# Moving two clears of a sum buffer from GpSimd to ScalarE and VectorE in a four-layer graph network

## The chip, the cores and the metric

The kernel runs on one core of a Trainium2 chip. The metric is the device time of one execution in microseconds; lower is better. All times in this document are microseconds (us) unless they are called ns.

## What is computed

A network of four graph layers with a layer norm in front of each and a residual sum behind each, on 3125 nodes of 256 features and 50000 edges:

```
edge_index = jnp.stack([src, dst])
h = jnp.maximum(_layernorm(x, axis=-1), 0.0)
x = x + _L0_gnn_ref(h, edge_index, ...)                  # sums of h[src] by dst, two products
h = jnp.maximum(_layernorm(x, axis=-1), 0.0)
x = x + _L1_gnn_ref(h, src, dst, edge_weight, edge_weight_n2, ...)   # sums in both directions, gates
h = jnp.maximum(_layernorm(x, axis=-1), 0.0)
x = x + _L2_gnn_ref(h, src, dst, edge_weight, ...)       # sums of h[dst] by src, two products
h = jnp.maximum(_layernorm(x, axis=-1), 0.0)
x = x + _L3_gnn_ref(h, ..., edge_index, 16)              # edge network with 512 hidden features
```

The sums over edges are what the change touches. In each of them the rows of h that the edges name are gathered, weighted, and added up per node.

## The kernel before

The nodes lie in 25 blocks of 128. The kernel first sorts the 50000 edges by their end node, with TensorE, VectorE and ScalarE (`sort`, `place_edges`, `take_order`); in this part GpSimd scatters 290 columns of edge records to memory (`scatter`, L803), and later, behind the first sum pass, another 110 ("late scatters").

Then come four sum passes over the sorted edges. A pass takes the edges in 196 groups of 256. For each group ScalarE copies two columns of row numbers to a small buffer (`stage_group`, L1034), GpSimd issues two indirect gathers of 128 rows each (`gather_pair`, L827, two instructions for a group, 391 in a pass), TensorE multiplies the gathered rows by a one-hot matrix that VectorE has made (L2084), and VectorE adds the result to the node block's sums (`add_pair`, L1484). Three passes are narrow (rows of 256 features: the first, the second and the fourth); the third is wide (512 features, L853). The gathered rows lie in a ring of seven groups (`RING_G`): a group's slot is staged again only when TensorE is done with the group that was in it. SyncE passes on each landing (`relay`). The gathers read `table`, the rows of h in memory, which SyncE stores from SBUF in six pieces as ScalarE makes them (`store_table`, L671 and L673); GpSimd waits for all of them (`table_ready`).

Each engine has one queue, in program order. The narrow passes' sums, `agg_flat[0]`, are 128 partitions x 6450 columns of f32 in SBUF. They share that space with the sort's scratch, so they are cleared behind the sort (first clear) and, because the second pass uses them again, behind the first layer's last reading of them (second clear). Before, both clears are `clear(0)` on GpSimd (L870): the first between the early scatters and the first pass's gathers (L885), the second among the late scatters, ahead of the last ten (L899). VectorE waits on the semaphore `sums_clear` ahead of each pass's additions (L1653, L1677).

Around the first clear, VectorE ends `place_edges` and waits for TensorE to finish the sort's products; then `take_order` copies the result (L1610), ScalarE turns the index columns (L1113), and behind that stages the first seven groups (`stage_first(0)`). Around the second, VectorE and ScalarE make the layer norm, ScalarE stages the first seven groups of the second pass (`stage_first(1)`), both copy the transposed rows (`take_transposes(1)`), VectorE takes the statistics of a batch norm (`node_stats`, L1682) and makes the first one-hot matrices (`pass_start(1)`), ScalarE normalizes 14 tiles (L1132), and then stages the rest (`stage_rest(1)`).

Of the kernel before, what the change touches and what calls it, by code (L numbers as in the profile page):

```python
# [12 lines left out]
P = 128  # L13
# [5 lines left out]
NB = -(-N // P)  # L19
# [23 lines left out]
S = D + 2  # L43
LN_EPS = 1e-5
SC = 10
# [13 lines left out]
LATE = EC - HALVES * SC  # L59
# [12 lines left out]
UNITS = NB  # L72
FULL_T = 3
STORE2 = 2
FOLD_AT = 8
RING_W = 6
WITS = GROUPS // RING_W
# [16 lines left out]
def cols(n):  # L94
    return slice(n * W, n * W + width(n))
# [33 lines left out]
def gnn_kernel(nc, a, out):  # L129
    f32, bf16, f16, i32 = mybir.dt.float32, mybir.dt.bfloat16, mybir.dt.float16, mybir.dt.int32  # L130
    f32r = mybir.dt.float32r
    ALU, ACT, AX = mybir.AluOpType, mybir.ActivationFunctionType, mybir.AxisListType
# [11 lines left out]
    with ctx:  # L144
# [21 lines left out]
        agg_flat = [acc[:, o * NB * S:(o + 1) * NB * S] for o in range(2)]  # L166
# [48 lines left out]
        ones = sb("ones", [P, P], f32)  # L215
# [234 lines left out]
        sums_clear = sem("sums_clear")  # L450
# [12 lines left out]
        rdeg_ready = sem("rdeg_ready")  # L463
# [68 lines left out]
        def wait_filled(eng, stage, k):  # L532
            b, c = jobs[stage][k]
            eng.wait_ge(filled[b], c)
            return ps[b]
# [5 lines left out]
        def bank(stage, k):  # L541
            return jobs[stage][k][0]
# [33 lines left out]
        def _(sp):  # L576
# [120 lines left out]
            weight(W2e, "L3_gnn_W2", w_loaded[3])  # L697
            for t0 in range(0, NB, STORE2):
                t1 = min(t0 + STORE2, NB)
                sp.wait_ge(normed, 2 * NB + t1)  # L700
# [54 lines left out]
        def _(pool):  # L755
# [110 lines left out]
            def table_ready(layer):  # L866
                pool.wait_ge(tab_written, 16 * (NB // GROUP + 1) * (layer + 1))

            def clear(which):
                nc.gpsimd.memset(agg_flat[which], 0.0).then_inc(sums_clear, 1)  # L870

            def all_filled(st):
                b, c = jobs[st][-1]
                pool.wait_ge(filled[b], c)
# [7 lines left out]
                    h = PRE_H + m  # L882
                    scatter_half((i, h // STB + 1, h), h % STB)
            pool.wait_ge(order_ready, 2)
            clear(0)  # L885
            table_ready(0)
            gathers(0, table, rowsbuf)

# [2 lines left out]
            for k in range(LATE):  # L891
                col = HALVES * SC + k
                pool.wait_ge(sc_done[col % SPLIT], 16 * (col // SPLIT))
                pool.sem_inc(stages_begun, 1)
                scatter(col, late_slot[:, k:k + 1], late_rec[:, k, :])
                if k == LATE - SC - 1:
                    all_filled("back0")
                    pool.wait_ge(rdeg_ready, 1)
                    clear(0)  # L899

            table_ready(1)
            gathers(1, table, rowsbuf)
# [62 lines left out]
        def _(act):  # L965
# [57 lines left out]
            def take_transposes(layer):  # L1023
                for g in range(len(TG)):
                    take_transpose(layer, g)
# [83 lines left out]
                    weigh(i * COLS + k, k // RING, k % RING)  # L1109


            src = wait_filled(act, "turn_i0", 0)
            nc.scalar.copy(idx_t.rearrange("p t h n -> p (t h n)"), src[0:HALF_U, :]).then_inc(emptied[bank("turn_i0", 0)], 1)  # L1113
            act.wait_ge(rec0_ready, 1)
            stage_first(0)
            take_transposes(0)
# [8 lines left out]
            norm_rows(1)  # L1125
            stage_first(1)
            take_transposes(1)

            bn_deviation(3, 2)
            for f in range(2):  # L1130
                for n in range(NT):
                    nc.scalar.activation(TT[:, f, cols(n)], TT[:, f, cols(n)], ACT.Identity, bias=bC[:, f:f + 1],  # L1132
                                         scale=bA[:, f:f + 1]).then_inc(act_ready, 1)
# [134 lines left out]
        def _(dve):  # L1268
# [8 lines left out]
            V = nc.vector  # L1277
# [235 lines left out]
            def pass_start(n):  # L1513

                copy_lw(n * ITERS, n)
                for j in range(LEAD):
                    make_hot(n * ITERS, j, PASSES[n][1])
# [87 lines left out]
                                       middle, None, ALU.add)  # L1605

            def take_order():
                dve.wait_ge(placed, 1)
                p = [ps[k][:, 0:CHUNKS] for k in range(PARTS)]
                V.tensor_copy(recs[0][:, :, 3], p[0]).then_inc(idx_ready, 1)  # L1610
                make_sel(0)
                V.tensor_scalar(recs[0][:, :, 0], p[0], float(MID), None, ALU.add)
                link(V.tensor_scalar(code_i, p[1], -1.0, None, ALU.add))
                link(V.tensor_scalar(nib_i, code_i, 4, None, ALU.arith_shift_right))
                V.tensor_scalar(recs[0][:, :, 1], nib_i, 1.0, None, ALU.add)
                take_index(0, 3, float(MID)).then_inc(emptied[bank("pick_i0", 0)], 1)
                wait_emptied(dve, "pick_i0", 0)
                dve.sem_inc(rec0_ready, 1)
                V.tensor_scalar(word_i, p[3], 2048.0, None, ALU.add)
                link(V.tensor_scalar(nib_i, code_i, 15, 12, ALU.bitwise_and, ALU.logical_shift_left))  # L1620
                V.tensor_copy(recs[0][:, :, 2], p[2])
                link(V.tensor_tensor(word_i, word_i, nib_i, ALU.bitwise_or))
                link(V.tensor_tensor(weight_i, weight_i, word_i, ALU.bitwise_or))
# [26 lines left out]


            take_transposes(0)
            dve.wait_ge(sums_clear, 1)  # L1653

            sum_pass(0)
            gin_input("z0", eps_col[0], "up0", 4)
# [5 lines left out]
            for n in range(NT):  # L1662
                for f in range(2):
                    k = n * 2 + f
# [9 lines left out]

            take_transposes(1)

            dve.wait_ge(sums_clear, 2)  # L1677

            def node_stats(f):

                for n in range(NT):
                    last = V.bn_stats(bst[:, f, n, :], TT[:, f, cols(n)])  # L1682
                link(last)

            node_stats(0)
            node_stats(1)
            pass_start(1)
            bn_scale(3, 2, "L1_gnn_gamma", "L1_gnn_beta")

# [131 lines left out]
                ln_scale(n, slice(own.start, own.stop))  # L1821

            take_transposes(2)
            dve.wait_ge(sums_clear, 4)
            sum_pass(3)
            for t in range(NB - 8, NB):
                wait_emptied(dve, "own2", t)
# [57 lines left out]
                    V.tensor_tensor(pf[t % PFS][0:r, :], src[0:r, :], b1bc[0:r, :],  # L1885
                                    ALU.add).then_inc(emptied[bank("p3", t)], 1)

            dve.wait_ge(sums_clear, 8)

            def join(I, g):  # L1890

# [531 lines left out]
```

## Time and profile before

| what | value |
|---|---|
| time, median of 3 runs | 3456.37 us (3456.29 to 3459.37) |
| profiled execution, its own time | 3450.46 us |
| its span (first to last instruction) | 3448.7 us |
| mean granted TensorE clock in it | 0.888 |
| busy: TensorE | 2791.2 us (81%) |
| busy: VectorE | 2150.5 us (62%) |
| busy: ScalarE | 1125.7 us (33%) |
| busy: GpSimd | 2387.1 us (69%) |

The profiled execution is one run; its time is the span and 1.76 us around it, and it lies 5.91 us under the median of the timed runs. Busy shares are means over stages with different limits, so the rows further down are taken stage by stage. GpSimd's busy time is mostly the issuing of indirect transfers; the transfers themselves run on other hardware.

### The profile page before, as it was taken

What the parts mean: (1) busy time and instruction counts of PE and PEld (TensorE: products, weight loads), DVE (VectorE), ACT (ScalarE), POOL (GpSimd) and SP (SyncE); (2) the same over time, 40 slices, a digit from 0 to 9 for tenths busy, and PEclk for the clock granted to TensorE, in tenths of its full rate; (3) what the DMA queues carried; (4) which work ended last, traced back from release to release, by engine and by line L of the source; (5) the groups of instructions that cost most, each with busy time, mean ns of one, the idle gap of its engine ahead of it and who ended that gap; (6) DMA issues with size and microseconds to landing.
All of it is one profiled execution on the core that took longest, in us unless ns stands there. A gap on an engine that the chain in (4) does not pass through costs nothing.

```text
span 3448.7 us, 54967 instructions
## 1 busy us (share of the span) xinstructions
PE 2791.2 (81%) x11378; PEld 1786.6 (52%) x11379; DVE 2150.5 (62%) x6455; ACT 1125.7 (33%) x3022; POOL 2387.1 (69%) x2462
## 2 busy tenths in 40 slices
PE   4899966666795778878999887666668999999999
PEld 2444444444443454444333335444444479999998
DVE  7999943443346555556777655444444588888884
ACT  1899900000134000000000004000003567777772
POOL 4777777777777777777777776777772066666662
PEclk6999977777797889989999998777779999999999
DMA  4000033333205344446777773333331357777774
GB/s 150 2 2 2 2 96 104 104 104 105 82 2 168 106 115 125 127 125 186 208 208 209 207 207 99 104 104 103 103 104 34 116 158 210 218 210 214 214 212 142
DMA packets 184287, 438.90 MB, mean 127 GB/s; under 512 B 53892, under 2 KB 78591, under 8 KB 184201
## 3 DMA queue, kind: packets, MB, share of 16 engines
q0 software_dynamic: 135568, 372.32, 37.8%
q1 hardware_dynamic: 48633, 65.55, 5.8%
q8 instruction: 40, 0.66, 0.1%
q14 instruction: 46, 0.38, 0.0%
HBM read 403.39 MB, written 34.24 MB: 127 GB/s over the span
## 4 chain that ended last, share of the span: by engine, by line
PE 45%; issue 17%; DVE 13%; POOL 11%; DMA 10%; ACT 2%; DVEq 1%; ACTq 0%; POOLq 0%; SPq 0%
PE psum L2084 14%; PE psum L2365 11%; POOL acc L827 7%; PE psum L2105 7%; PE psum L2353 6%; DMA acc<-table,stg_idx 6%; DMA H<-gtable,stg_idx 3%; DVE H L1592 3%; DVE H L1593 2%; POOL recs L803 2%; DVE H L1590 2%; POOL H L853 1%; PE psum L2124 1%; PE psum L2393 1%; PE psum L2321 1%
## 5 line engine op out<-in xcount | busy, mean ns | idle before, releaser
L827 POOL DMA_INDIRECT acc<-table,stg_idx x1170 | 1120.3, 958 | 362.3 <-issue 325.9
L2084 PE MATMUL psum<-acc,oh 128*128 x2600 | 899.8, 495 | 456.0 <-DVE oh L1473 107.0
L2084 PEld LDWEIGHTS psum<-acc,oh 128*128 128x128 f32 x2600 | 596.2, 245 | 756.6 <-issue 663.9
L1034 ACT CAST stg_idx<-rec 128x2 int32 (+1 forms) x784 | 149.4, 193 | 1776.9 <-PE psum L2084 1315.4
L1484 DVE TENSOR_TENSOR acc<-acc,psum 128x257 f32 (+1 forms) x660 | 278.8, 422 | 648.5 <-PE psum L2084 633.2
L947 POOL DMA_INDIRECT TT<-qtable,stg_row x440 | 421.9, 959 | 199.8 <-issue 163.8
L1475 DVE TENSOR_SCALAR oh<-iota,stg_lw 128x128 f32<-128x128 f32 x1320 | 405.4, 365 | 92.7 <-issue 91.5
L853 POOL DMA_INDIRECT H<-gtable,stg_idx x391 | 374.6, 958 | 119.2 <-issue 98.1
L2105 PE MATMUL psum<-H,oh 128*128 x880 | 406.9, 604 | 42.4 <-SPq L640 32.3
L2365 PEld LDWEIGHTS psum<-oh,TT 128*128 128x128 f32 x3520 | 426.3, 191 | 19.2
L2365 PE MATMUL psum<-oh,TT 128*128 128x128 f32 x3520 | 427.7, 275 | 0.0
L803 POOL DMA_INDIRECT recs<-acc,sst_idx x290 | 300.7, 1037 | 121.2 <-issue 84.7
L2173 PE MATMUL psum<-H 125*128 125x440 bf16 x1600 | 314.7, 351 | 14.5 <-ACT H L987 13.1
L1896 DVE TENSOR_TENSOR TT<-TT,psum 128x1024 f32<-128x1024 f32 x220 | 268.4, 1220 | 80.8 <-DMA TT<-qtable,stg_row 29.1
L2105 PEld LDWEIGHTS psum<-H,oh 128*128 128x128 f32 x880 | 158.4, 189 | 281.8 <-issue 280.9
L1237 ACT ACTIVATE TT<-TT 128x1024 f32<-128x1024 f32 x220 | 233.2, 1060 | 161.5 <-DVE TT L1896 156.2
L2353 PE MATMUL psum<-PT,ohT 128*128 x880 | 258.3, 415 | 12.3 <-issue 11.4
L2173 PEld LDWEIGHTS psum<-H 125*128 125x128 f16 (+1 forms) x1600 | 142.3, 98 | 187.2 <-issue 76.5
L1903 DVE TENSOR_TENSOR H<-H,psum 128x512 f32 x220 | 150.8, 685 | 35.0 <-PE psum L2365 33.8
L1492 DVE TENSOR_TENSOR H<-H,psum 128x256 f32 x220 | 92.3, 420 | 128.0 <-PE psum L2105 126.6
L2353 PEld LDWEIGHTS psum<-PT,ohT 128*128 128x128 f32 x880 | 150.4, 191 | 33.8 <-issue 15.7
L987 ACT ACTIVATE H<-H 125x128 f16<-125x128 bf16 x400 | 154.3, 386 | 0.0
(269 smaller groups left out, 3091.4 us busy)
## 6 DMA issues: line engine op xcount, KB each, us to landing
acc<-table,stg_idx POOLq DMA_INDIRECT x1173, 2.8
TT<-loc_dram SPq DMA_DIRECT2D x22, 320.0 KB, 4.8
TT<-qtable,stg_row POOLq DMA_INDIRECT x440
Wm<-loc_dram SPq DMA_DIRECT2D x22, 320.0 KB, 4.8
H<-gtable,stg_idx POOLq DMA_INDIRECT x391, 3.7
gtable<-H SPq DMA_DIRECT2D x24, 256.0 KB, 2.1
qtable<-H SPq DMA_DIRECT2D x24, 256.0 KB, 2.1
table<-H SPq DMA_DIRECT2D x8, 640.0 KB
```

The source lines that it names most:

```text
L803: pool.indirect_dma_start(out=recs_dram[k], out_offset=bass.IndirectOffsetOnAxis(ap=index, axis=0), in_=rec, in_offset=None).then_inc(sc_d ...
L827: pool.indirect_dma_start(out=dst[:, c, 0:D], out_offset=None, in_=src, in_offset=bass.IndirectOffsetOnAxis(ap=stg_idx[:, c:c + 1], axis=0 ...
L853: pool.indirect_dma_start(out=ring_rows[0:r, c, :], out_offset=None, in_=gtable, in_offset=bass.IndirectOffsetOnAxis(ap=stg_idx[0:r, c:c + ...
L947: pool.indirect_dma_start(out=hbuf[:, c, :], out_offset=None, in_=qtable, in_offset=bass.IndirectOffsetOnAxis(ap=stg_row[:, q * CH_IT + c: ...
L1475: last = V.tensor_scalar(oh[:, c, :], iota1[:, :], stg_lw[:, c, 0:1], stg_lw[:, c, wcol:wcol + 1], ALU.is_equal, ALU.mult)
L1484: V.tensor_tensor(at, at, sum_bank(j)[:, 0:w], ALU.add).then_inc(added, 1)
L1896: V.tensor_tensor(t, t, spread_banks(g), ALU.add).then_inc(joined, 1)
L2084: last = mm(sum_bank(j)[:, 0:w], oh[:, 2 * j + k, :], rows_flat[:, ds(start[j] + k * S, w)], start=(k == 0), stop=(k == 1))
L2105: last = mm(sum_bank(j)[:, 0:w], oh[:, 2 * j + h, :], rows_in[:, ds(start[j] + h * step, w)], start=(h == 0), stop=(h == 1))
L2173: last = mm(ps[k][:, 0:CHUNKS], ring[:, c, :], hi_ring[:, c, :], start=False, stop=False)
L2353: last = mm(dst[:, k, :], ohT[:, 2 * j + k, :], PTf[:, ds(block0 * (2 * HID // P) + part * HID, HID)], start=(part == 0), stop=(part == 1))
L2365: last = mm(hidden_bank(g)[:, k * P:(k + 1) * P], hbuf[:, c, k * P:(k + 1) * P], oh[:, c, :], start=(c == 2 * j), stop=(c == 2 * j + 1))
```

## The change

The two clears leave GpSimd's queue. The first is split: VectorE clears columns 0 to 3000 at the start of `take_order`, ScalarE columns 3000 to 6450 behind the copy of the index columns. The second is done by ScalarE alone, behind `take_transposes(1)`. ScalarE clears with an activation that reads one column of ones, repeated, with a scale of zero. GpSimd no longer waits for the end of the first layer in the middle of the late scatters. VectorE's wait for the second clear goes from ahead of `node_stats` to behind it; the counts that later waits ask for rise by one.

```
+CLEAR0 = 3000
...
-            def clear(which):
-                nc.gpsimd.memset(agg_flat[which], 0.0).then_inc(sums_clear, 1)
-
...
             pool.wait_ge(order_ready, 2)
-            clear(0)
             table_ready(0)
             gathers(0, table, rowsbuf)
...
                 scatter(col, late_slot[:, k:k + 1], late_rec[:, k, :])
-                if k == LATE - SC - 1:
-                    all_filled("back0")
-                    pool.wait_ge(rdeg_ready, 1)
-                    clear(0)
...
+            def clear_sums(first, end):
+
+                nc.scalar.activation(agg_flat[0][:, first:end], ones[:, 0:1].to_broadcast([P, end - first]), ACT.Copy,
+                                     scale=0.0).then_inc(sums_clear, 1)
+
             src = wait_filled(act, "turn_i0", 0)
             nc.scalar.copy(idx_t.rearrange("p t h n -> p (t h n)"), src[0:HALF_U, :]).then_inc(emptied[bank("turn_i0", 0)], 1)
+            clear_sums(CLEAR0, NB * S)
             act.wait_ge(rec0_ready, 1)
             stage_first(0)
...
             stage_first(1)
             take_transposes(1)
+            clear_sums(0, NB * S)
...
             def take_order():
+                V.memset(agg_flat[0][:, 0:CLEAR0], 0.0).then_inc(sums_clear, 1)
                 dve.wait_ge(placed, 1)
...
             take_transposes(0)
-            dve.wait_ge(sums_clear, 1)
+            dve.wait_ge(sums_clear, 2)
...
             take_transposes(1)
 
-            dve.wait_ge(sums_clear, 2)
-
...
             node_stats(0)
             node_stats(1)
+            dve.wait_ge(sums_clear, 3)
             pass_start(1)
...
-            dve.wait_ge(sums_clear, 4)
+            dve.wait_ge(sums_clear, 5)
...
-            dve.wait_ge(sums_clear, 8)
+            dve.wait_ge(sums_clear, 9)
```

## Rows read from the trace of the kernel before

**Rows 1.** Busy time by stretch: from:to, length, each engine's busy time (instructions), clock, DMA.

```profile
436.00:929.00 493.00, 327.31 (x889) 212.92 (x888) 198.63 (x704) 37.92 (x193) 373.68 (x393) 0.74 0.36 104
1076.00:1569.00 493.00, 363.84 (x1166) 231.01 (x1166) 273.78 (x867) 46.16 (x206) 374.15 (x391) 0.88 0.42 125
```

**Rows 2.** GpSimd's groups: first pass, late scatters, early scatters, third pass.

```profile
L827 POOL DMA_INDIRECT acc<-table,stg_idx x390 | 372.3, 955 | 118.7 <-issue 112.6 <-ACT stg_idx L1034 6.1
L803 POOL DMA_INDIRECT recs<-acc x110 | 106.4, 967 | 34.9 <-issue 32.2 <-DMA recs<-acc 2.7
...
L803 POOL DMA_INDIRECT recs<-acc,sst_idx x290 | 300.7, 1037 | 121.2 <-issue 84.7
...
L853 POOL DMA_INDIRECT H<-gtable,stg_idx x391 | 374.6, 958 | 119.2 <-issue 98.1
```

**Rows 3.** GpSimd in order of time, first clear: start, length, instruction, idle before.

```profile
430.82 5.50 POOL L870 MEMSET acc<- 128x6450 f32 x1
436.48 0.99 POOL L827 DMA_INDIRECT acc<-table,stg_idx  x1 [0.16 <-issue]
...
454.20 0.95 POOL L827 DMA_INDIRECT acc<-table,stg_idx  x1 [0.30 <-issue]
```

**Rows 4.** GpSimd in order of time, second clear.

```profile
1057.24 5.50 POOL L870 MEMSET acc<- 128x6450 f32 x1
1062.91 0.97 POOL L803 DMA_INDIRECT recs<-acc  x1 [0.17 <-issue]
...
1075.63 0.98 POOL L827 DMA_INDIRECT acc<-table,stg_idx  x1 [0.30 <-issue]
...
1093.34 0.95 POOL L827 DMA_INDIRECT acc<-table,stg_idx  x1 [0.30 <-ACT stg_idx L1034]
```

**Rows 5.** ScalarE in order of time, around both clears.

```profile
425.19 0.58 ACT L1113 COPY H<-psum 110x512 f32<-110x512 f32 x1 [3.54 <-PE psum L2018]
428.99 0.76 ACT L1034 CAST stg_idx<-rec 128x2 int32<-128x2 f32 x7 [3.22 <-DVEq L1618]
...
443.12 0.19 ACT L1034 CAST stg_idx<-rec 128x2 int32 x1 [4.26 <-PE psum L2084]
...
1064.99 3.09 ACT L1021 COPY TT<-psum 128x512 f32<-128x512 f32 x7
...
1080.39 9.21 ACT L1132 ACTIVATE TT<-TT,bC,bA 128x512 f32<-128x512 f32 x14 [0.82 <-DVE bC L1564]
1089.50 0.27 ACT L1034 CAST stg_idx<-rec 128x2 int32 x2
```

**Rows 6.** VectorE in order of time, around both clears.

```profile
420.77 0.32 DVE L1593 TENSOR_SCALAR H<-H 125x128 f16<-125x128 f16 x1
423.48 0.93 DVE L1610 COPY rec<-psum 128x440 f32<-128x440 f32 x1 [2.39 <-PE psum L2176]
...
1068.58 7.58 DVE L1682 BATCH_NORM_STATS2 bst<-TT 128x6 f32<-128x512 f32 x14
```

**Rows 7.** ScalarE's groups by shape: one instruction at two widths.

```profile
L1146 ACT ACTIVATE acc<-acc 128x1024 f32<-128x1024 f32 x6 | 6.3, 1045 | 13.8 <-DVE acc L1494 13.8
...
L1146 ACT ACTIVATE acc<-acc 128x256 f32<-128x256 f32 x1 | 0.4, 401 | 0.0
```

**Rows 8.** VectorE's groups by shape: short memsets and a long plain row.

```profile
L1633 DVE MEMSET TT<- 128x75 f32 x1 | 0.1, 121 | 0.0
...
L1632 DVE MEMSET epst<- 128x1 f32 x1 | 0.1, 59 | 1.2 <-PEq L2411 1.2
...
L1831 DVE TENSOR_TENSOR H<-H 128x1024 f32<-128x1024 f32 x1 | 1.2, 1219 | 0.0
```

**Rows 9.** TensorE in order of time: the first unit of the first pass.

```profile
441.83 1.13 PE L2084 MATMUL psum<-acc,oh 128*128 x4 [3.15 <-DVE oh L1473]
```

**Rows 10.** SyncE in order of time: the second pass's last table store.

```profile
1065.26 0.25 SPq L673 DMA_DIRECT2D table<-H  x1
```

**Rows 11.** The chain that ended last: the fourth pass's last table store.

```profile
2109.83 4.85 DMA table<-H
```

More of the change, by code:

```diff
@@ L74 @@
 STORE2 = 2
+CLEAR0 = 3000
 FOLD_AT = 8
@@ L867, in table_ready @@
                 pool.wait_ge(tab_written, 16 * (NB // GROUP + 1) * (layer + 1))
-            def clear(which):
-                nc.gpsimd.memset(agg_flat[which], 0.0).then_inc(sums_clear, 1)
             def all_filled(st):
@@ L884, in _ @@
             pool.wait_ge(order_ready, 2)
-            clear(0)
             table_ready(0)
@@ L895, in _ @@
                 scatter(col, late_slot[:, k:k + 1], late_rec[:, k, :])
[L896 to L899, printed above, removed]
             table_ready(1)
@@ L1109, in _, with clear_sums @@
                     weigh(i * COLS + k, k // RING, k % RING)
+            def clear_sums(first, end):
+                nc.scalar.activation(agg_flat[0][:, first:end], ones[:, 0:1].to_broadcast([P, end - first]), ACT.Copy,
+                                     scale=0.0).then_inc(sums_clear, 1)
             src = wait_filled(act, "turn_i0", 0)
             nc.scalar.copy(idx_t.rearrange("p t h n -> p (t h n)"), src[0:HALF_U, :]).then_inc(emptied[bank("turn_i0", 0)], 1)
+            clear_sums(CLEAR0, NB * S)
             act.wait_ge(rec0_ready, 1)
@@ L1127, in _ @@
             take_transposes(1)
+            clear_sums(0, NB * S)
             bn_deviation(3, 2)
@@ L1607, in take_order @@
             def take_order():
+                V.memset(agg_flat[0][:, 0:CLEAR0], 0.0).then_inc(sums_clear, 1)
                 dve.wait_ge(placed, 1)
@@ L1652, in _ @@
             take_transposes(0)
-            dve.wait_ge(sums_clear, 1)
+            dve.wait_ge(sums_clear, 2)
             sum_pass(0)
@@ L1675, in _ @@
             take_transposes(1)
-            dve.wait_ge(sums_clear, 2)
             def node_stats(f):
@@ L1686, in _ @@
             node_stats(1)
+            dve.wait_ge(sums_clear, 3)
             pass_start(1)
@@ L1823, in _ @@
             take_transposes(2)
-            dve.wait_ge(sums_clear, 4)
+            dve.wait_ge(sums_clear, 5)
             sum_pass(3)
@@ L1886, in _ @@
                                     ALU.add).then_inc(emptied[bank("p3", t)], 1)
-            dve.wait_ge(sums_clear, 8)
+            dve.wait_ge(sums_clear, 9)
             def join(I, g):
```

## The prediction

> **What bounds the kernel now.** Times are microseconds from the start of the profiled span, unless they are called ns. I read the busy time by stage first. In the first sum pass (436 to 929) TensorE is busy 327.31 of 493.00, at a mean clock of 0.74 of full speed, VectorE 198.63, ScalarE 37.92; in the second pass (1076 to 1569) no engine fills its stretch either [rows 1]. The groups of GpSimd's instructions say why. In the first pass it issues 390 gathers of 955 ns each, with 118.7 of idle time before them, nearly all of it "issue", about 0.30 for each: 372.3 + 118.7 = 491.0 of the 493, so the queue that issues gathers never rests. The 110 late scatters between the passes go at the same pace, 967 ns and some 0.30, and so do the third pass's 391 gathers (958 ns) [rows 2]; the second and the fourth pass repeat the pattern. In the four passes and between the first two, the end is set by GpSimd's row of issues, and any other work in that row costs its full length. Then the order of time on GpSimd: both clears stand in that row. The first runs from 430.82 for 5.50, and the first gather follows at 436.48 [rows 3]. The second starts at 1057.24, takes 5.50, and ten scatters and then the second pass's first gather (1075.63) come behind it [rows 4].
>
> **The change part by part.**
>
> *First clear off GpSimd.* Without it the first gather comes one issue gap (0.30) behind 430.82, at about 431.13 instead of 436.48: 5.35 earlier. It needs its first indices, which ScalarE copies from 428.99 on [rows 5]. In front of that copy ScalarE now gets 3450 columns. Its two rows of one instruction at 1024 and 256 columns (1045 and 401 ns) give 0.84 ns a column and 187 ns fixed [rows 7], so 3.08. It comes behind the copy that ends at 425.19 + 0.58 = 425.77 and fills ScalarE's wait of 3.22 up to 428.99 almost exactly [rows 5]: it ends at 428.9, at no cost. GpSimd looks for the first index at 430.8, so even a clear 1.5 longer would cost nothing; without that cover each microsecond is one lost.
>
> *VectorE's 3000 columns* start where place_edges ends, 420.77 + 0.32 = 421.09, in a wait of 2.39 that ends at 423.48 [rows 6]. No row has a long memset of VectorE. Its short ones (75 columns 121 ns, 1 column 59 ns) give 0.84 ns a column, hence 2.6; the slowest plain row, 1024 columns in 1219 ns, gives 3.6 [rows 8]; below, the wait itself is the floor, because a clear under 2.39 shows nowhere. I take 2.6: the copy at 423.48 moves by 0.2 (up to 1.2 at the other end). That moves the whole chain to the first indices, 428.99 to 429.2 (430.2), still ahead of 430.8. Cost nothing.
>
> *Does the first pass follow?* TensorE's first unit is at 441.83, after an idle time of 3.15, so it can be ready no sooner than 438.7 and was waiting since [rows 9]. It will start 0 to 3.1 earlier while the gathers start 5.35 earlier, so it runs up to 5.35 behind its data at first. The ring holds seven groups of two gathers; the fifteenth gather needs the first group's slot staged again. That was done at 443.12 + 0.19 = 443.31 [rows 5] and the fifteenth gather stood at 454.20 [rows 3], now at 448.85: 5.5 are left even if TensorE starts no earlier. TensorE is idle 165.7 of 493.00 in the pass [rows 1] and catches up. So the pass, the layer's matrix products, the late scatters and the layer norm behind it all end 5.35 earlier.
>
> *Second clear off GpSimd.* Told in the old times, the scatter at 1062.91 goes to 1057.24 + 0.30, again 5.35 earlier; ten scatters later the first gather could start at 1070.28 instead of 1075.63. It also needs the table's last store, issued at 1065.26 [rows 10]. In the later layer such a store was 4.85 on the way [rows 11]; by that it lands at 1070.1, and with the 0.9 or so to the gather this is 1071.0, a gain of 4.6.
>
> *But the ring fills again.* The fifteenth gather of this pass stood at 1093.34 [rows 4] and would now come at about 1088.0 (1088.8 by the store). It needs ScalarE to stage the first freed slot, and ScalarE does so only behind its 14 normalizations from 1080.39 for 9.21, at 1089.50 to 1089.64 for the first [rows 5]. These hang on VectorE's statistics and their finish, not on GpSimd, and do not move. So the fifteenth gather comes at 1089.64 plus some 0.18 of wake-up, 1089.82. The gain that lasts is 1093.34 - 1089.82 = 3.52; 1.8 of the clear come back as a wait of GpSimd.
>
> *Second clear on ScalarE.* 6450 columns at 0.84 and 0.19 are 5.6. Behind the transposes' copies, 1064.99 + 3.09 = 1068.08 [rows 5], it ends at 1073.7. VectorE now waits for it after the statistics that run from 1068.58 for 7.58, to 1076.16 [rows 6]: 2.5 to spare. ScalarE's next work waits for VectorE behind that. Cost nothing; a clear over 8.1 would delay pass_start, the normalizations and the staging by the excess. The moved waits and counts of sums_clear ask for the same writes and cost nothing.
>
> **The sum.** 5.35 + 3.52 = 8.87 less. The profiled execution took 3450.46 (span 3448.7), which makes 3441.6. The median of the runs is 3456.37, 5.91 above the profiled one; I set the difference against the median: 3456.37 - 8.87 = **3447.5**, or -0.26%. About 0.2% (6.9) is what a measurement of this kernel can tell from no change.
>
> A rule of the Trainium skill speaks against the VectorE part. The rows first: the 290 early scatters, beside a busy VectorE, take 1037 ns on average, the late ones 967 [rows 2]. The rule ("SBUF — State Buffer", section "Who interferes with whom"): VectorE in a two-port mode shuts GpSimd out of the shared port for a whole instruction, and GpSimd needs that port to write its descriptors; an instruction with at most one SBUF input outside those modes does not. The rows agree with a small interference of that sort, and none shows a long memset. By the milder half the sum stays 8.87; by the other it is that of the third rival.
>
> **The rivals.**
> - *The ring does not bind.* If staging comes sooner than I think, the second gain is 4.6 to 5.35 and the sum 9.9 to 10.7: 3445.7 to 3446.4. For it: the ring had 3.7 to spare here before (1093.34 less 1089.64). Against: that is less than 4.6. Chance 0.08.
> - *One gain is lost on the way.* Scatters wait for earlier scatters of their queue, and ten of them now run beside the table's stores; or TensorE, with its clock at 0.74, does not catch up in the first pass. If the first gather of the second pass comes 3.5 later than 1070.28 its gain is about 1.8, at 5.4 later nothing; if the first pass gains only TensorE's earlier start of up to 3.1, the sum is at most 6.6. Together 3.5 to 6.6: 3449.8 to 3452.9. Against: no engine but GpSimd is short of time in either place. Chance 0.14.
> - *VectorE's clear holds back the scatters.* GpSimd's scatters up to 430.82 are in its row. If a clear of 2.6 (up to 3.6) shuts them out for its length, the first gain is 2.75 (1.75) and the sum 6.3 (5.3): 3450.1 to 3451.1. Chance 0.10.
> - *Nothing arrives,* because the four passes turn out to end on TensorE's clock or the transfers: 3454 to 3458. Against: rows 2. Chance 0.07.
> - *Slower: ScalarE's clear is slow.* Its source is one column read over and over, which no ScalarE row shows. Its place is twice in front of staging. At p ns a column the first gain is 10.2 - 3.45p (p over 1.4), the second 11.6 - 6.45p (p over 1.25); their sum is zero at p = 2.2, and at 2.9 the kernel is 6.9 slower, 3463. The rows' 0.84 is far below. Chance 0.03.
>
> **How the numbers follow.** My forecast has 0.58. Its own range is 3446.5 to 3449 (a wake-up or a store late by one microsecond, and the 3 by which the runs shown differ). The range reaches over the first and third rival and most of the second: 3444.8 to 3452, which leaves out the rest of the second, the fourth and the fifth. Faster by over 0.2%: most of mine, all of the first rival and the fast edge of the third, 0.67. Within 0.2%: the second, most of the third, the fourth and the mild half of the fifth, 0.29. Slower: 0.04.
>
> **What would show it.** In the new profile GpSimd has no clear near 431 or in the late scatters; the first gather stands near 431.1; the first pass's gathers run without a gap and end 5.3 earlier; ScalarE's clears take 3.1 and 5.6, VectorE's about 2.6; VectorE does not wait for sums_clear. In the second pass the fifteenth gather waits about 1.8 for ScalarE's staging, and from there on everything is 8.9 earlier. A gap in the scatters at 421 to 424, a first gather of the second pass that waits for the table, a gap in the later gathers or ScalarE's clear at over 1.25 ns a column would make the prediction wrong.

## The result and the profile after

Over ten runs each on one chip, the changed kernel takes 3446.57 us (3442.76 to 3448.95) and the kernel before 3455.65 (3452.20 to 3459.37): 9.08 less, ratio 0.9974, 95% interval 0.9966 to 0.9982, which is 6.2 to 11.7 us. The forecast was 3447.5. Its profiled execution took 3442.76 with a span of 3441.0, 7.7 less than that of the profile before.

GpSimd in order of time after the change, around both places and in the second pass (answers to [rows 3] and [rows 4]; start, length, instruction, idle before):

```profile
428.98 0.97 POOL L804 DMA_INDIRECT recs<-acc,sst_idx  x1 [0.30 <-issue]
430.64 0.98 POOL L828 DMA_INDIRECT acc<-table,stg_idx  x1 [0.70 <-ACT stg_idx L1027]
...
448.28 0.95 POOL L828 DMA_INDIRECT acc<-table,stg_idx  x1 [0.30 <-issue]
...
921.56 0.91 POOL L843 DMA_INDIRECT acc<-table,stg_idx  x1 [0.30 <-issue]
922.77 1.02 POOL L804 DMA_INDIRECT recs<-acc  x1 [0.30 <-issue]
...
1063.06 0.96 POOL L804 DMA_INDIRECT recs<-acc  x1 [0.30 <-issue]
1064.49 0.98 POOL L828 DMA_INDIRECT acc<-table,stg_idx  x1 [0.46 <-issue]
...
1068.84 0.95 POOL L828 DMA_INDIRECT acc<-table,stg_idx  x1 [0.84 <-issue]
...
1083.36 0.99 POOL L828 DMA_INDIRECT acc<-table,stg_idx  x1 [0.99 <-ACT stg_idx L1027]
...
1210.76 0.95 POOL L828 DMA_INDIRECT acc<-table,stg_idx  x1 [1.63 <-ACT stg_idx L1027]
...
1559.82 0.90 POOL L843 DMA_INDIRECT acc<-table,stg_idx  x1 [0.30 <-issue]
```

No clear stands in the row any more. At three gathers the profile shows a wait for ScalarE's staging: the first of all, by 0.40 more than the usual 0.30, the fifteenth of the second pass (forecast), and one in the middle of that pass, at 1210.76 (not forecast; before, no gather of the pass waited so). The one at 1210.76 is the second gather of its pair: the program lets it wait for no staging of its own, and what holds it up is told with the runs b0 and a0.

VectorE, ScalarE and SyncE around the two places (answers to [rows 5], [rows 6] and [rows 10]), one fence for each engine:

```profile
420.88 2.56 DVE L1608 MEMSET acc<- 128x3000 f32 x1 [0.57 <-issue]
423.36 0.87 DVE L1611 COPY rec<-psum 128x440 f32<-128x440 f32 x1
...
1061.72 7.58 DVE L1681 BATCH_NORM_STATS2 bst<-TT 128x6 f32<-128x512 f32 x14
1069.33 0.18 DVE L1465 COPY stg_lw<-rec 128x30 f32<-128x30 f32 x1
```

```profile
425.00 0.58 ACT L1111 COPY H<-psum 110x512 f32<-110x512 f32 x1 [4.14 <-PE psum L2018]
425.49 3.08 ACT L1107 ACTIVATE acc<-ones 128x3450 f32<-128x3450 f32 x1
429.62 0.76 ACT L1027 CAST stg_idx<-rec 128x2 int32<-128x2 f32 x7 [1.05 <-DVEq L1619]
...
1058.11 3.09 ACT L1014 COPY TT<-psum 128x512 f32<-128x512 f32 x7
1061.09 5.58 ACT L1107 ACTIVATE acc<-ones 128x6450 f32<-128x6450 f32 x1
1072.17 0.29 ACT L1070 ACTIVATE bA<-bmv,epst 128x2 f32<-128x2 f32 x1 [5.50 <-DVE bmv L1557]
1073.29 9.21 ACT L1132 ACTIVATE TT<-TT,bC,bA 128x512 f32<-128x512 f32 x14 [0.82 <-DVE bC L1564]
1082.40 0.46 ACT L1027 CAST stg_idx<-rec 128x2 int32 x4
```

```profile
1058.37 0.25 SPq L674 DMA_DIRECT2D table<-H  x1
```

The clears take 2.56, 3.08 and 5.58. At the second place VectorE goes from its statistics to the next copy without a wait, and ScalarE has 5.50 of idle time behind the clear.

Four more of GpSimd's rows before the change, which the sums below need: the last early scatter, the first pass's last gather, the first late scatter, the second pass's last gather.

```profile
429.86 0.97 POOL L803 DMA_INDIRECT recs<-acc,sst_idx  x1 [0.30 <-ACT stg_idx L1034]
...
927.63 0.92 POOL L842 DMA_INDIRECT acc<-table,stg_idx  x1 [0.30 <-issue]
928.85 1.02 POOL L803 DMA_INDIRECT recs<-acc  x1 [0.30 <-issue]
...
1568.09 0.90 POOL L842 DMA_INDIRECT acc<-table,stg_idx  x1 [0.30 <-issue]
```

The ledger of the profiled pair, from these rows and [rows 3, 4, 10]: the last early scatter comes 0.88 earlier for reasons outside the change. From it to the first gather 1.66 instead of 6.62: 4.96 gained. The first pass and the step to the late scatters give 0.24. From the first late scatter to the last table store the layer's own chain took 135.60 instead of 136.41, 0.81, again no part of the change. From that store to the fifteenth gather 24.99 instead of 28.08: 3.09 gained. From there to the pass's last gather 476.46 instead of 474.75: 1.71 lost. That makes 8.27 at the end of the second pass, and 0.6 is lost over the rest of the kernel. What the change itself leaves at the end of the second pass is 4.96 + 0.24 + 3.09 - 1.71 = 6.6. That lies in the interval of the timed runs, and so does the forecast's 8.87; the time alone can't tell them apart.

### The profile page after: what moved, and what is told of

It is laid out like the page before. It is cut to its first block, busy times and chain, and to the rows that moved or that the text cites. A ratio compares the mean times of both kernels' runs of the same rounds, so it can differ in the third digit from the quotient of the medians.

```text
span 3441.0 us, 54968 instructions
## 1 busy us (share of the span) xinstructions
PE 2791.8 (81%) x11378; PEld 1787.4 (52%) x11379; DVE 2152.7 (63%) x6456; ACT 1133.7 (33%) x3024; POOL 2376.1 (69%) x2460
## 4 chain that ended last, share of the span: by engine, by line
PE 46%; issue 15%; POOL 10%; DMA 10%; DVE 4%; ACT 2%; DVEq 1%; ACTq 0%; POOLq 0%; SPq 0%
PE psum L2084 14%; PE psum L2365 11%; PE psum L2105 7%; POOL acc L828 6%; DMA acc<-table,stg_idx 6%; PE psum L2353 6%; DMA H<-gtable,stg_idx 3%; POOL recs L804 2%; PE psum L2321 2%; PE psum L2124 1%; PE psum L2393 1%; POOL H L854 1%; PE psum L2281 1%; DVE oh L1473 1%; DVE acc L1484 1%
```

## The experiments

All kernels run here carry one addition. The values from tables that waits compare with are checked to lie in their bounds, so the first two runs are the kernels before and after with that addition (the line numbers of the first-layer code move by a few). Each was timed in five rounds beside the kernel before, whose medians in the three groups were 3453.81, 3453.98 and 3454.15; an interval of 95% is 0.09% to either side, 3.1 us.

| kernel | median | ratio to the kernel before | first late scatter to last store | store to 15th gather | store to the pass's last gather |
|---|---|---|---|---|---|
| before, profiled | | | 136.41 | 28.08 | 502.83 |
| after, profiled | | 0.9974 | 135.60 | 24.99 | 501.45 |
| b0 | 3457.95 | 1.0014 | 137.69 | 27.75 | 504.91 |
| a0 | 3451.49 | 0.9992 | 136.56 | 25.00 | 504.80 |
| e1_first_only | 3452.35 | 0.9998 | 138.33 | 26.32 | 505.09 |
| e2_second_only | 3456.22 | 1.0009 | 137.28 | 25.00 | 504.60 |
| e3_norms_later | 3448.90 | 0.9984 | 137.96 | 24.53 | 503.18 |
| e8_fold_spaced | 3446.15 | 0.9978 | 138.15 | 25.00 | 500.53 |
| e9_both | 3445.30 | 0.9978 | 137.99 | 24.53 | 499.91 |
| e10_before_spaced | 3453.03 | 0.9998 | 136.81 | 27.76 | 502.31 |
| e4_clear_twice | 3452.18 | 0.9995 | 138.00 | 28.04 | 509.13 |
| e5_all_vector | 3454.10 | 1.0002 | 138.14 | 25.00 | 504.80 |
| e6_all_scalar | 3452.12 | 0.9994 | 137.22 | 24.99 | 505.08 |
| e11_best | 3446.97 | 0.9980 | 137.39 | 24.52 | 499.73 |

The last three columns come from the start times of GpSimd's and SyncE's instructions in each profile; the store is the second pass's last table store, the gathers are those of the second pass.

### The two kernels with the addition (b0, a0)

```
-                tab[:, ds(at, count)], engines=[eng], min_val=0, max_val=top,
-                skip_runtime_bounds_check_because="counted from the sorted edges")[1]
+                tab[:, ds(at, count)], engines=[eng], min_val=0, max_val=top)[1]
```

> The kernel before, with one addition that all the kernels of this study carry: each value that a wait on a semaphore takes from a table is checked to lie in its bounds (on TensorE and ScalarE, five and seven values at a time). Theory A (GpSimd's row of issues is the bound): the checks stand beside waits and cost under 2 us; 3454 to 3458, within 0.1% of the kernel without them. Rival: the checks delay TensorE's units where it has no slack (the weight products inside the second pass, the late layers): 3460 or more, and then all further runs are to be read against this one alone.

> The changed kernel with the same checks. Theory A: 7 to 9 us less than the run before it in this list. Its trace has the ring's wait of about 1.2 at the fifteenth gather of the second pass, and, if the stall of 1.3 near 1210 hangs on the ring having been left short there, that one again; if it came from one low stretch of TensorE's clock, it is absent or elsewhere.

The addition costs 4.1, more than the 2 expected, and the rival's place is where it shows. In the second pass, where TensorE makes the weight products between sum units (rounds 8 to 12), gathers of b0 wait 1.9 more than usual. The ring is what gives: its slack, the time from the end of ScalarE's copy into a slot to the gather that uses it, falls there to 2.93 before, 1.25 after, and 0.78 in both b0 and a0. About 0.8 is the least it can be, as the gathers that waited for staging show. The change is worth 6.46 in this pair, a little less than the 7 expected, with waits of 1.55, 1.69 and 0.98 over the usual near 1211, 1214 and 1236. So the unforecast wait recurs.

The wait of 1.69 near 1214, like the one of 1.33 near 1211 after the change, has a second part. Both stand at the second gather of the pass's 57th pair, whose first gather has already gone. GpSimd's queue takes up its waits ahead of gathers that it has still to issue, and the starts of its wait instructions show where it stops. After the change, around the 2nd and the 57th pair (count, length in ns, first and last start):

```profile
L826 POOLq EVENT_SEMAPHORE  x2: 17/17/17, 1065.0 to 1068.7; - x2
...
L826 POOLq EVENT_SEMAPHORE  x2: 17/17/17, 1207.0 to 1210.6; - x2
```

The wait for the 57th pair is passed when ScalarE's copy for it has ended at 1206.93. Then the queue takes up nothing until 1210.5, and the pair's second gather starts at 1210.76. Such a stop of 3.5 to 3.65 stands at the 2nd, 57th, 108th and 159th pair of the second pass in all 14 profiles. Where the copy is early enough, nothing is seen of it. In the nine profiles in which the second gather of the 57th pair waits, it starts 3.83 or 3.84 behind the copy, so this pair needs a slack of about 2.6 and not of 0.8. What the queue does in the stop is open.

### One clear at a time (e1, e2)

In e1 the second clear is back on GpSimd; in e2 the first is:

```
 (e1)
+                if k == LATE - SC - 1:
+                    all_filled("back0")
+                    pool.wait_ge(rdeg_ready, 1)
+                    clear(0)
...
-            clear_sums(0, NB * S)
 (e2)
+            clear(0)
             table_ready(0)
...
-            clear_sums(CLEAR0, NB * S)
...
-                V.memset(agg_flat[0][:, 0:CLEAR0], 0.0).then_inc(sums_clear, 1)
```

> Only the first clear is moved; the second stands on GpSimd among the late scatters as before. Theory A (each clear costs its length in GpSimd's row, and what gives a part back is in the second pass only): 5.0 to 5.4 less than the kernel before with the checks, the clear of 5.50 seen near 1051, no wait at the second pass's fifteenth gather, since all engines come to it 5 earlier together. Rival B (the first pass ends on TensorE, which is late to start): 3.1 at most. Rival C (a stall in the second pass that any earlier start runs into): 3 to 4.

> Only the second clear is moved; the first stands on GpSimd ahead of the first gather. Theory A: the first gather of the second pass comes 5.2 earlier, the fifteenth 3.5 to 4.1 after the ring's wait for ScalarE, the pass's end 2 to 4 earlier because the ring is left short where the weight products are made; total 2 to 4 less than the kernel before with the checks, and this run's gain and that of the first alone add up to that of both within 1.5. Rival D (the ring gives all of it back): within 1 of the kernel before. Rival E (no ring wait): 5.3.

The first alone is worth 5.60 and the second 1.73, together 7.3 against 6.46 for both: within the interval they add up. The first clear's gain is the size forecast, and the first pass takes 491.48 from its first gather to its last, 491.54 in b0, so TensorE's late start there costs nothing that lasts. The second's gain is at the low end, below the 2 to 4 expected, and the table gives two reasons. With the clear on GpSimd, the fifteenth gather comes when GpSimd's row gets there; with it on ScalarE, 25.00 behind the last store, in every kernel that normalizes first and clears once. The two chains run side by side. The layer's chain up to the store took between 135.6 and 138.3 in these profiles, and each microsecond by which it is longer is one that the second move doesn't gain. The other reason is the middle of the pass: counted from the store, e2 is 2.75 ahead of b0 at the fifteenth gather and 0.31 ahead at the pass's last (504.60 against 504.91). In e2 the first gather waits for that store, which no row of the profiled pair shows so plainly:

```profile
1072.11 0.98 POOL L831 DMA_INDIRECT acc<-table,stg_idx  x1 [2.00 <-DMA table<-H]
```

From the store's issue to the first gather it is 6.12 to 6.37 in all ten kernels with the second clear moved.

### The order of ScalarE's work and the place of the weight products (e3, e8, e9, e10)

```
 (e3, e9)
             for f in range(2):
+                stage_rest(1, 2 * f + 1, 2 * f + 3)
                 for n in range(NT):
...
-            stage_rest(1)
+            stage_rest(1, 5)
 (e8, e9, e10)
-FOLD_AT = 8
+FOLD_AT = 5
...
-PRE_AT = FOLD_AT + 5
+PRE_AT = FOLD_AT + 8
...
-                sum_pass(1, FOLD_AT + q, FOLD_AT + 1 + q)
+                sum_pass(1, FOLD_AT + 2 * q, FOLD_AT + 2 + 2 * q)
```

> The changed kernel with ScalarE's 14 normalizations taken out of the way of the second pass's first staging: seven behind its second round of seven slots, seven behind its fourth. Theory A (the wait at the fifteenth gather is ScalarE's order of work): that wait, 0.5 to 0.7 over the usual 0.30, and the gap of 0.5 at the third gather's place if it hangs on the same, are gone. Theory F (the weight products in the middle of the pass are what sets its end, by the ring): what this frees is waited for near 1210 instead, the pass ends within 0.4 of the changed kernel with the checks, and the time is the same within 1. Rival: the freed time stays, 0.5 to 1.2 less.

> The changed kernel with the weight products of the second pass spread: they start at round 5 instead of 8 and stand two rounds apart instead of one. Theory F: TensorE has a round of slack between them, the slack of the ring stays above 3, the waits of 1.5, 1.7 and 1.0 for staging between 1205 and 1250 are gone, and the pass ends about 4.5 earlier than that of the changed kernel with the checks: 3446 to 3448 by its median of 3451.5. Rival (those waits come from a low stretch of TensorE's clock wherever the products stand): the same waits some 35 us earlier, and the same time.

> Both edits. Theory F: the fifteenth gather's wait is gone and no wait follows in the pass, so the 0.5 to 1.2 of the first edit now stay: 0.5 to 1.5 less than the spread products alone. Rival: no difference between the two, because the table's last store, not the ring, sets the start.

> The kernel before (clears on GpSimd) with the weight products spread as above. Theory F: only its own waits of 1.9 in that stretch are gone, 1 to 2.5 less than the kernel before with the checks; the change is then worth 8.5 to 10 between this run and the spread changed kernel, against 6.5 between the two that have the products close together. Rival: the change is worth 6 to 7 in both pairs, and the products have nothing to do with it.

With the normalizations moved (e3, e9), the fifteenth gather has no wait and comes 24.53 behind the store. So the wait of 0.99 after the change is ScalarE's order of work, as the forecast said; 0.47 comes back. The fourth gather's gap of 0.54 over the usual ([0.84 <-issue], within 0.02 in all kernels with the second clear moved and in no other) stays. It is the queue's stop at the 2nd pair, told above. After the change it begins at 1065.0, behind the first gather's start at 1064.49; before, it began at 1074.2, ahead of the first gather at 1075.63, and was over in time.

With the products spread (e8), the waits for staging in the middle of the pass are gone. The smallest slack behind the pass's first slots rises from 0.78 to 4.14, the pass ends 4.27 sooner behind the store than in a0 (4.5 expected), and the time is 3446.15, in the range expected. The gathers that wait in the second pass of e8 are all at its start:

```profile
1067.71 0.98 POOL L831 DMA_INDIRECT acc<-table,stg_idx  x1 [4.19 <-DMA table<-H]
...
1072.07 0.95 POOL L831 DMA_INDIRECT acc<-table,stg_idx  x1 [0.83 <-issue]
...
1086.34 0.95 POOL L831 DMA_INDIRECT acc<-table,stg_idx  x1 [0.73 <-ACT stg_idx L1030]
```

The rival, the same waits at the products' new place, falls. For e3 alone neither reading holds whole: its pass ends 1.6 sooner than a0's, where 0.4 at most was expected from one theory and 1.2 from the other, but near 1215 it still waits 1.69 over the usual, and its time is 2.6 less than a0's, more than either theory expected. For e9 the pass ends another 0.62 sooner than for e8, as expected; the time's 0.85 is too small to tell.

e10 goes against my expectation. The kernel before gains 4.9 from the spread products too, where 1 to 2.5 was expected, and the change is then worth 6.88 with the products spread and 6.46 with them close: the rival's 6 to 7, not 8.5 to 10. By the time, then, in the kernels with the addition the crowded products took about the same from both. The profiles tell the two apart: spreading the products ends the pass 2.60 sooner behind the store without the change (b0 to e10) and 4.27 sooner with it (a0 to e8). A difference of 1.7 is less than the interval, so how much more the crowded products take from the changed kernel stays open. Between the profiles without the addition the waits in that stretch are 1.3 in the changed kernel and none before.

### The cover of the clears (e4, e5, e6)

```
 (e4)
             clear_sums(0, NB * S)
+            act.wait_ge(sums_clear, 3)
+            clear_sums(0, NB * S)
...
-            dve.wait_ge(sums_clear, 3)
+            dve.wait_ge(sums_clear, 4)
 (e5)
-CLEAR0 = 3000
+CLEAR0 = 6449
 (e6)
-CLEAR0 = 3000
+CLEAR0 = 1
```

> The changed kernel with ScalarE's second clear done twice, the second time behind the first: 11.3 in place of 5.6. Theory A (the start of the second pass hangs on the layer's own chain: transposed rows, clear, one-hot matrices, normalizations, staging; the clear has 2.6 to spare behind VectorE's statistics): VectorE now waits for it, the one-hot matrices, the normalizations and the first staging come 3.0 to 3.3 later, counted from the table's last store, the fifteenth gather comes 28.0 to 28.3 behind that store instead of 25.0, and the time is 2 to 3.5 more than the changed kernel with the checks (ratio to the kernel before 1.0000 +- 0.0005). Rival (the gathers are paced by something else there): fifteenth gather still 25.0 behind the store, same time.

> The first clear all on VectorE (6449 columns; ScalarE is left one). Theory A: it takes 5.5, ends 3.2 behind the end of the sort's products plus 0.7 already seen, so the first indices are 2.9 later, the first gather waits 2.5 to 3.5 for ScalarE's staging, and the kernel is 2 to 3 slower than the changed one with the checks; the scatters beside the clear keep 0.97 each and gaps of 0.30. Rival (the long clear shuts GpSimd out of writing its descriptors): a gap or a stretched scatter of up to 5 among the four that fall beside it, and a loss of 5 instead of 3.

> The first clear all on ScalarE (6449 columns; VectorE is left one). Theory A: it takes 5.6 from about 425.5 and ends near 431.1, the first staging comes 1.4 later than in the changed kernel, the first gather near 432.0, waiting 1.5 to 2.0 for it; VectorE's copy behind the sort's products is 0.7 earlier and gives nothing. 1 to 2 slower than the changed kernel with the checks in the first pass, too little to tell by the time. Rival (the ring or TensorE's late start hides it): the first pass ends where it did.

e4: the clears take 11.19, VectorE waits 3.08 behind its statistics, and the fifteenth gather stands 28.04 behind the store, in the range of 28.0 to 28.3. First VectorE, then GpSimd:

```profile
1065.53 7.58 DVE L1686 BATCH_NORM_STATS2 bst<-TT 128x6 f32<-128x512 f32 x14
1076.19 0.18 DVE L1470 COPY stg_lw<-rec 128x30 f32<-128x30 f32 x1 [3.08 <-issue]
```

```profile
1090.23 0.95 POOL L831 DMA_INDIRECT acc<-table,stg_idx  x1 [3.77 <-ACT stg_idx L1030]
```

So 5.58 fits with 2.6 to spare, and what goes over 8.1 was paid in full at the fifteenth gather; the pass ends 4.33 later than in a0 (509.13 against 504.80). The ratio moved by only 1.0 us against a0's, less than the 2 to 3.5 expected and less than the interval, and the profiled execution, 3457.64, is the slowest of e4's eleven. So the loss is shown in the pass of that execution and not in the time.

e5: the clear on VectorE takes 5.43. The scatters beside it go on as ever, and the price is paid behind them, by the first gather:

```profile
422.41 0.97 POOL L807 DMA_INDIRECT recs<-acc,sst_idx  x1 [0.30 <-issue]
423.69 0.96 POOL L807 DMA_INDIRECT recs<-acc,sst_idx  x1 [0.30 <-issue]
424.95 0.97 POOL L807 DMA_INDIRECT recs<-acc,sst_idx  x1 [0.31 <-issue]
426.23 0.97 POOL L807 DMA_INDIRECT recs<-acc,sst_idx  x1 [0.30 <-issue]
...
434.56 0.98 POOL L831 DMA_INDIRECT acc<-table,stg_idx  x1 [4.83 <-ACT stg_idx L1030]
```

```profile
421.51 5.43 DVE L1611 MEMSET acc<- 128x6449 f32 x1 [1.29 <-issue]
```

The wait of 4.53 over the usual is more than the 2.5 to 3.5 expected, and the ratio is 0.10% worse than a0's, about 3.5 us. The rival on the port falls: under the rule of the Trainium skill that the forecast weighed ("SBUF — State Buffer", section "Who interferes with whom") these memsets behave as an instruction outside the two-port modes.

e6 missed. A late first gather was expected (1.5 to 2.0 of wait), and it has none: 430.42, [0.30 <-issue]. The staging is later, as expected: ScalarE's clear runs from 423.68 to 429.26, and the staging starts 10.07 behind the end of `place_edges`, against 9.31 in the profile after the change. But GpSimd's last early scatter ends 11.01 behind that point, where it ends 9.63 or 9.64 behind it in all seven profiles with the split at 3000 columns. GpSimd's row came 1.4 later against the sort and so hid the staging; why it did is open. With 9.63 the first gather would have waited about 1.2, an estimate from these rows (10.07, the copy's 0.19 and 0.83 behind it, less 9.63 and the usual 0.30). So this run does not show that the split is free.

### What the runs point to (e11)

e9 with `CLEAR0 = 2300`.

> What the runs point to: the changed kernel with VectorE's part of the first clear cut from 3000 to 2300 columns (1.96, inside its wait of 2.4), the normalizations moved behind the first staging, and the weight products spread. Theory A: first gather 0.30 behind the last scatter, no wait for staging in the second pass, only the wait for the table's last store left; ratio to the kernel before 0.9975 to 0.9980, as the run without the cut, 0 to 0.5 less than it. Rival (ScalarE's larger part, 3.7, is late for the first staging): first gather 0.4 to 0.8 later.

VectorE's 2300 columns take 1.98, the first staging starts at 427.34, right behind ScalarE's clear of 3.67, and the first gather has the usual gap of 0.30. GpSimd's row is late against the sort here too (its last early scatter ends 11.48 behind `place_edges`), but the staging, 8.20 behind that point, would also be in time for a row at 9.63, which leaves 8.9. The pass's last gather is 499.73 behind the store, the best of all. The time is 0.9980, [0.9971, 0.9989], level with e8 and e9. This includes the addition, which alone costs 0.14%. Without it the three would stand near 0.9965, an estimate from that cost; such a kernel was not tried, so that one of them beats the changed kernel is not shown.

## Why the prediction was right, and where it was not

The time (3447.5 forecast, 3446.57 measured) and the sign are right, and so is the main mechanism: work in GpSimd's row costs its length, and taking it out of the row gives it back until another chain is late. By its steps:

- **First clear, 5.35:** 4.96 from the last scatter to the first gather in the profiled pair, 5.60 by the time of e1. The step that ScalarE's and VectorE's parts "cost nothing" is off by 0.40, and three terms of it were too small. VectorE's clear took the 2.6 forecast but began 0.57 behind the end of `place_edges`, so the copy behind it started 0.66 later against that end than before, where 0.2 was forecast. The work from that copy to the first staging took 6.26 instead of 5.51, with a granted clock of 0.68 between 423.0 and 429.5, where before it was 0.81 between 423 and 429 (rows below). And the sum left out the 1.02 from the start of the staging to the gather (0.19 for the copy and 0.83 behind it). The wait is not in every profile with this split: e1, e4 and e8 have it (0.41), where the work behind the copy took 6.26 or 6.27, and a0, e3 and e9 don't, where it took 5.69 to 5.85. That the clear makes this work slower is not shown: with the first clear on GpSimd it took 4.95 (b0) to 6.16 (e10). The split at 3000 leaves no slack; e11's 2300 columns leave some.
- **The first pass follows:** right. It took 0.23 less than before, with no gap behind the first gather.
- **Clears' lengths:** 2.56, 3.08 and 5.58 against 2.6, 3.08 and 5.6. The rival of a slow ScalarE clear falls on 0.83 ns a column, from 3.08 and 5.58.
- **Second clear, the store:** forecast 5.75 from its issue to the first gather, measured 6.12 to 6.37. This term was sized by one store of a later layer ([rows 11]).
- **Second clear, the ring:** forecast in mechanism and place, 3.52 in size; measured 3.09 at the fifteenth gather. The copy for the freed slot started at 1082.40, took 0.19 as a single one does, and the gather stood at 1083.36, so the wake-up is about 0.78, not 0.18. That is more than the 0.43 by which the gain fell short.
- **"From there on everything is 8.9 earlier":** this step failed. The forecast looked for the ring's limit only at the start of the second pass. In the middle of the pass the weight products fill TensorE, and there the slack was 2.93 at its smallest before and 1.25 after. The copy and the first gather of the pass's 57th pair, before and then after, show how it went:

```profile
1214.31 0.19 ACT L1034 CAST stg_idx<-rec 128x2 int32 x1 [7.64 <-PE psum L2084]
1217.80 0.96 POOL L827 DMA_INDIRECT acc<-table,stg_idx  x1 [0.30 <-issue]
...
1206.74 0.19 ACT L1027 CAST stg_idx<-rec 128x2 int32 x1 [7.62 <-PE psum L2084]
1208.19 0.95 POOL L828 DMA_INDIRECT acc<-table,stg_idx  x1 [0.30 <-issue]
```

Counted from the table's last store, the gather came 2.72 earlier (149.82 instead of 152.54), but the copy, which waits for TensorE to free the slot, ended only 0.68 earlier (148.56 instead of 149.24). So the slack of this pair fell from 3.30 to 1.26, under the 2.6 that it needs, and its second gather waited 1.33 over the usual. In this pair of profiles TensorE also ran slower ahead of the products: after, eight sum products took 3.55 instead of 2.00:

```profile
1167.05 2.08 PE L2084 MATMUL psum<-acc,oh 128*128 x4 [1.69 <-SPq L652]
1169.63 3.55 PE L2084 MATMUL psum<-acc,oh 128*128 x8 [0.51 <-SPq L652]
1175.98 5.37 PE L2219 MATMUL psum<-H 128*128 128x512 f32 x8 [2.79 <-DVE acc L1698]
...
1204.52 7.46 PE L2084 MATMUL psum<-acc,oh 128*128 x20 [2.02 <-issue]
```

The same rows of the kernel before, eight and twenty products:

```profile
1179.02 2.00 PE L2084 MATMUL psum<-acc,oh 128*128 x8 [1.42 <-SPq L651]
...
1212.09 6.12 PE L2084 MATMUL psum<-acc,oh 128*128 x20 [1.21 <-SPq L651]
```

The busy time and the granted clock (the third number from the end) by stretch, first after, then before:

```profile
423.00:429.50 6.50, 4.55 (x18) 4.25 (x19) 4.93 (x11) 3.56 (x2) 4.98 (x6) 0.68 0.03 2
1155.00:1163.00 8.00, 6.61 (x36) 5.22 (x34) 5.94 (x18) 0.77 (x4) 6.17 (x7) 0.95 0.36 101
1163.00:1172.00 9.00, 5.57 (x14) 3.76 (x15) 3.71 (x14) 0.58 (x3) 6.87 (x8) 0.67 0.39 120
1204.00:1211.00 7.00, 6.48 (x17) 5.21 (x18) 2.72 (x9) 0.58 (x3) 4.16 (x6) 0.55 0.33 99
```

```profile
423.00:429.00 6.00, 4.30 (x21) 3.57 (x20) 4.90 (x10) 0.60 (x2) 4.50 (x5) 0.81 0.03 2
1165.00:1173.00 8.00, 7.17 (x34) 5.55 (x33) 6.00 (x18) 0.96 (x5) 6.17 (x7) 0.85 0.38 110
1173.00:1182.00 9.00, 4.26 (x16) 2.80 (x16) 4.73 (x15) 0.58 (x3) 6.87 (x8) 1.00 0.45 117
```

In the work ahead of the products the clock was at its upper level (1.00, 2.4 GHz) before, from 1173 to 1182; after, from 1163 to 1172, it was part of the time at the lower one (0.50, 1.2 GHz). Just ahead TensorE had been busy 7.17 and 6.61 of 8. The units from 1204.52 on ran at a mean clock of 0.55. That the crowded products use up the slack is shown by e8, where they are spread and the waits in the middle are gone. That the slow eight products ahead of them bring the wait is not shown: in e4 these took 2.00 and the 57th pair's gathers waited 1.20 and 1.69 over the usual, in b0 they took 2.00 and its second gather waited 0.97. Why the clock is low just there is open too: the same eight products took 2.93 in e1 and 3.37 to 3.68 in a0, e2, e5 and e6, so it goes neither with the moved second clear nor with the addition.

The rivals: a ring that doesn't bind, a port that shuts out, a slow ScalarE clear and no arrival at all are each refuted by rows above. The one that came nearest is a gain partly lost on the way, though by TensorE's work in the middle of the second pass, not by the scatters or the first pass. Its range, 3.5 to 6.6, holds the 6.6 of the ledger and the 6.46 of b0 and a0 at its edge; the timed 9.08 lies outside it. Two of the signs that were to make the prediction wrong are there: a gap in the later gathers, and a first gather of the second pass that waits for the table, plainly in e2 (1.70 over the usual), by 0.16 at most after the change. So the closeness of 9.08 to 8.87 is in part luck: the sum lacks the 1.71 lost behind the fifteenth gather, and the profiled pair's 7.7 holds 0.88 and 0.81 that are no part of the change. How much of the 9.08 is the change and how much is the spread of runs (6 to 7 us for either kernel) stays open.

## What to carry to other kernels

Taking work out of the row that sets the pace is worth its length only until the next chain binds, so price that chain from its own anchor (here the table's last store plus 25.0), not from the row's old times. A ring's slack has to be read over the whole pass, not only where the moved work sat: its smallest value, here 2.93 beside unrelated products, is the most that an earlier start can spend, and a pair that needs more than the others leaves less. When an idle engine takes over a piece, fill its wait to less than the whole: a clear that ended 0.7 too late left the first gather no slack, and in four of seven profiles it waited 0.4.

## What was not expected of the hardware

- A memset of VectorE over f32 took 1.98, 2.56 and 5.43 for 2300, 3000 and 6449 columns, 0.83 ns a column between the first and the last, the same pace as ScalarE's activation that reads one repeated column (3.08 for 3450, 5.58 for 6450).
- From the end of ScalarE's small copy to a gather of GpSimd that waited for it: 0.78 to 0.89, and 0.78 at the fifteenth gather of the seven kernels in which that one waited. A second gather of a pair, at one of the stops of the next point, started 3.83 or 3.84 behind the copy.
- GpSimd's queue stopped for 3.5 to 3.65 at four fixed pairs of the second pass (2nd, 57th, 108th, 159th) in all 14 profiles. It cost nothing where the queue had run ahead, 0.54 at the 2nd pair and up to 1.69 at the 57th where it had not.
- The work from VectorE's copy behind the sort to the first staging took 4.95 in b0, where the granted clock was 1.00 (2.4 GHz) all the time, and 6.67 in e5, where it was 0.50 (1.2 GHz). In the seven profiles with the split at 3000 columns it took 5.69 to 6.27, which decided whether the first gather waited.
